# A hybrid block of eight tiles: transposed queries come from products of two tiles at once, and the orders of all engines change

## The edit

- `project` computes only keys and values. `project_q` computes the queries of two tiles, transposed from the start: the rounded weights are the stationary operand and h of both tiles (256 columns) moves. It writes the whole bank GB.
- h_hi and h_lo hold four tiles instead of one. `turn_k` transposes keys alone; `evac_kv` evicts 256 columns of keys and the values; `evac_q` evicts the queries of two tiles at once.
- On ScalarE the table of Exp is loaded first, and the decays' first half stands ahead of the rounding of the weights; ScalarE now rounds the thirds of queries and values, VectorE that of the keys.
- `fill_f` puts four products of ones into the list of TensorE ahead of `project_q(3)`. Some products of ones of the warm-up and of the tail move.
- The constants are regrouped in `c` and `sm`, and two blocks of them go to `pr`; wo goes to the buffer of xs later in the program.
- The lists of TensorE, VectorE, ScalarE and GpSimd are new from end to end.

```diff
-        h_hi = sb("h_hi", [P, D], F32R)
-        h_lo = sb("h_lo", [P, D], F32R)
-        qk = sb("qk", [P, 2, 2 * D])
+        h_hi = sb("h_hi", [P, 4, D], F32R)
+        h_lo = sb("h_lo", [P, 4, D], F32R)
+        kf = sb("kf", [P, 2, D])
...
             def hi_h(n):
                 since(act, p_hT, n + 1)
-                since(act, p_proj, n)
-                act.activation(h_hi[:], p_banks(n)[0][:, 0:D], ACT.Copy).then_inc(p_hi, 1)
-
-            def evac_qkv(n):
+                since(act, p_proj, n - 3)
+                since(act, p_q, (n - 2) // 2)
+                act.activation(h_hi[:, n % 4], p_banks(n)[0][:, 0:D], ACT.Copy).then_inc(p_hi, 1)
+
+            def evac_kv(n):
                 since(act, p_proj, n + 1)
                 since(act, p_turn, n - 1)
                 since(act, p_kl, min(n - 1, OWN))
-                act.activation(qk[:, n % 2], p_banks(n)[1], ACT.Copy).then_inc(p_qk, 1)
+                act.activation(kf[:, n % 2], p_banks(n)[1][:, 0:D], ACT.Copy).then_inc(p_k, 1)
...
-            def evac_qT(n):
-                since(act, p_turn, n + 1)
-                act.activation(qT[:, n], p_banks(n)[1][:, 0:D].rearrange("p (k t) -> p k t", k=KH), ACT.Copy).then_inc(p_qT, 1)
+            def evac_q(n):
+                since(act, p_q, n // 2 + 1)
+                act.activation(qT[:, n - 1:n + 1], GB[:].rearrange("p (k n t) -> p n k t", k=KH, n=2),
+                               ACT.Copy).then_inc(p_qT, 1)
...
-            scaled_weights(1)
             exp_table()
             scaled_weights(2)
+            scaled_weights(0)
             hi_h(0)
-            ternary(1)
+            token_decays()
+            decays(0)
+            hi_h(1)
             ternary(2)
-            token_decays()
-            evac_qkv(0)
-            hi_h(1)
-            decays(0)
-            evac_qT(0)
+            ternary(0)
             hi_h(2)
+            evac_kv(0)
+            evac_kv(1)
             evac_kT(0)
-            evac_qkv(1)
+            evac_kT(1)
             folded_hi(0)
-            evac_qkv(2)
+            evac_kv(2)
+            decays(1)
             hi_h(3)
-            decays(1)
-            evac_kT(1)
+            evac_q(1)
             evac_kT(2)
-            evac_qT(1)
-            evac_qT(2)
             folded_hi(1)
...
+            def fill_f(n):
+                pe.wait_ge(s_blo, 2)
+                for _ in range(n):
+                    pe.matmul(TF[:, D:D + P], ones[:], ones[:], start=True, stop=True)
...
-                for i, to in enumerate((turned[:, 0:D], turned[:, D:2 * D], values[:, D:2 * D])):
+                for i, to in ((1, turned[:, 0:D]), (2, values[:, D:2 * D])):
...
+            def project_q(n):
+                pe.wait_ge(p_hi, n + 1)
+                pe.wait_ge(p_lo, n + 1)
+                pe.wait_ge(p_kT, 1 if n == 1 else n + 1)
+                if n == 1:
+                    pe.wait_ge(s_third, 2)
+                for f in range(KH):
+                    for k in range(KH):
+                        for h in (h_hi, h_lo):
+                            last = pe.matmul(GB[:, D * f:D * f + D], wqkv_t[:, k, P * f:P * f + P],
+                                             h[:, (n - 1) % 4:(n - 1) % 4 + 2, P * k:P * k + P],
+                                             start=(k == 0 and h is h_hi), stop=(k == KH - 1 and h is h_lo))
+                last.then_inc(p_q, 1)
...
             sum_magnitudes(0)
             warm_up(2)
+            turn_h(0)
             warm_up(10)
-            turn_h(0)
             warm_up(4)
-            project(0)
             turn_h(1)
             warm_up(4)
             turn_h(2)
-            turn_qk(0)
-            state_products(0)
+            project(0)
+            project(1)
             sum_magnitudes(1)
-            project(1)
+            turn_k(0)
+            turn_k(1)
             fold(0)
             project(2)
+            state_products(0)
+            turn_k(2)
+            state_products(1)
+            project_q(1)
             turn_h(3)
-            state_products(1)
-            turn_qk(1)
-            turn_qk(2)
             fold(1)
             state_products(2)
             project(3)
             scores(0)
-            turn_qk(3)
+            turn_k(3)
             state_products(3)
+            fill_f(4)
+            project_q(3)
             heads(0)
```

More of the change, by code:

```diff
@@ L450, in _ @@
             root_x(3)
+            biased_x(3)
             norms(4)
-            biased_x(3)
+            decayed_q(6)
+            own_heads(6)
+            keys(0)
             root_b(1)
-            keys(0)
             root_x(4)
@@ L708, in _ @@
             hi_z(0)
+            values_hi()
+            expert_hi(0, 0)
+            evac_kv(4)
+            evac_kT(4)
+            expert_hi(0, 1)
             expert_hi(1, 0)
             expert_hi(1, 1)
-            evac_qkv(4)
-            expert_hi(1, 2)
-            evac_kT(4)
             hi_h(5)
-            evac_qT(4)
-            expert_hi(0, 1)
             squares_o(1)
             hi_z(1)
+            evac_kv(5)
+            evac_kT(5)
+            expert_hi(1, 2)
+            hi_x(0)
+            expert_hi(0, 2)
             mixture_hi()
-            evac_qkv(5)
-            hi_x(0)
             expert_hi(1, 3)
+            gelu_table()
+            expert_hi(0, 3)
             gelu(0, 0)
[L724 to L730, removed]
             hi_z(2)
             squares_o(2)
-            first_share(0)
+            gelu(0, 1)
+            hi_h(6)
+            evac_q(5)
+            tanh(0)
             gelu(0, 2)
             gelu(0, 3)
+            first_share(0)
+            evac_kv(6)
             hi_x(1)
-            evac_qkv(6)
-            tanh(1)
             gelu(1, 0)
@@ L741, in _ @@
             hi_a(0)
-            evac_kT(6)
-            hi_h(7)
-            first_share(1)
             gelu(1, 2)
             gelu(1, 3)
-            evac_qT(6)
+            tanh(1)
+            hi_h(7)
+            evac_kT(6)
+            squares_o(3)
+            first_share(1)
             hi_z(3)
             hi_x(2)
[L750 to L753, removed]
-            hi_a(1)
[L755 to L759, removed]
+            evac_kv(7)
+            gelu(2, 0)
+            evac_kT(7)
+            tanh(2)
+            gelu(2, 1)
+            evac_q(7)
+            hi_b(0)
+            hi_a(1)
             first_share(2)
@@ L784, in _ @@
             hi_b(2)
-            squares_o(6)
+            first_share(4)
             hi_z(6)
             hi_x(5)
+            squares_o(6)
+            gelu(5, 0)
+            squares_o(7)
             hi_a(4)
+            gelu(5, 1)
             tanh(5)
-            gelu(5, 0)
-            first_share(5)
[L792 to L797, removed]
+            hi_z(7)
+            gelu(5, 2)
+            gelu(5, 3)
+            hi_b(3)
+            hi_x(6)
+            first_share(5)
+            gelu(6, 0)
+            gelu(6, 1)
             tanh(6)
-            gelu(5, 3)
-            gelu(6, 0)
             hi_b(4)
             hi_a(5)
-            gelu(6, 1)
             first_share(6)
@@ L1330, in _ @@
             scores(6)
-            turn_x(4)
-            project_k(1)
-            state_b(0)
-            router(4)
+            turn_b(1)
+            mix_out(2)
             project_out(5)
             sums(5)
-            turn_a(3)
+            turn_x(4)
+            state_b(0)
+            project_k(1)
             experts(4, 0)
             experts(4, 1)
+            experts(4, 2)
+            router(4)
+            turn_b(2)
+            inter(6)
+            turn_a(3)
+            experts(4, 3)
             mix_out(3)
-            experts(4, 2)
-            experts(4, 3)
-            inter(6)
-            turn_b(2)
             heads(6)
@@ L1845, in _ @@
             centred(5)
-            expert_lo(0)
+            add_state(4)
             residual_a(0)
-            add_state(4)
-            router_differences()
             stats_x(0)
             mean_x(0)
+            router_differences()
             lo_h(5)
+            expert_lo(0)
             expert_differences(3)
-            expert_lo(1)
-            lo_z(1)
-            norm_x(0)
-            mask(2, 0)
-            lo_x(0)
-            norm_sums(1)
+            norm_x(0)
+            lo_z(1)
+            mask(2, 0)
+            mask(2, 1)
+            norm_sums(1)
+            lo_x(0)
+            centred(6)
+            expert_lo(1)
+            residual_a(1)
             mixture_lo()
-            output_norm()
-            centred(6)
-            residual_a(1)
-            mask(2, 1)
             add_state(5)
+            expert_lo(2)
+            expert_lo(3)
+            stats_x(1)
             logits(0)
+            mean_x(1)
             best(0)
-            expert_lo(2)
+            places(0)
+            numbers(0)
             lead(0)
-            expert_lo(3)
-            places(0)
-            stats_x(1)
-            mean_x(1)
+            norm_x(1)
```

(154 more changed lines are left out.)

405 lines of the change are left out of this document (176 added, 229 removed).

## What the kernel has to compute

```python
x = x + attn_a(layernorm(x))     # attention with a decay, chunks of 128 tokens
x = x + ffn(layernorm(x))        # 8 experts, the best 2 of each token
x = x + attn_b(layernorm(x))     # linear attention with feature maps, chunks of 64
x = x + ffn(layernorm(x))

# attn_a
h = rmsnorm(x, qkv_norm_w)
q, k, v = split(h @ weight_quant(qkv_w).T)          # weights rounded to -1, 0, 1 times a scale
mask = where(t >= s, exp(-s_head * (t - s)), 0)
intra = einsum(einsum(q, k, mask), v)
cross = einsum(q, exp(-s_head * t), S)
S = exp(-s_head * 128) * S + einsum(k, exp(-s_head * (128 - t)), v)
out = rmsnorm(rmsnorm(scale * (intra + cross), norm_w), proj_norm_w) @ weight_quant(proj_w).T
```

## Where the time went without the edit

| | |
|---|---|
| time, median of 3 runs | 179.61 us (178.81 to 181.04) |
| the profiled execution | 178.97 us |
| its span on the slowest core (core 5) | 177.2 us |
| TensorE (PE) busy, share of the span | 167.4 us, 94% |
| VectorE (DVE) busy | 142.5 us, 80% |
| ScalarE (ACT) busy | 86.7 us, 49% |
| GpSimd (POOL) busy | 62.6 us, 35% |
| granted TensorE clock of the slowest core | 1.000 |
| HBM read | 7.96 MB, nearly all in the first 30 us |

### One profiled run, no edit

One profiled execution on the slowest core, in us unless ns is written; L12 is line 12 of the kernel. 1 busy time (PEld: TensorE's weight loads), 2 busy tenths in 40 slices (PEclk: granted clock), 3 DMA queues, 4 the chain that ended last, 5 costly groups with the idle time before them and its releaser, 6 DMA issues.

```text
span 177.2 us, 4296 instructions; the slowest of 8 cores (175.9 to 177.2 us)
## 1 busy us (share of the span) xinstructions
PE 167.4 (94%) x1526; PEld 146.2 (83%) x1526; DVE 142.5 (80%) x411; ACT 86.7 (49%) x216; POOL 62.6 (35%) x95
## 2 busy tenths in 40 slices
PE   7999988599999999999999999999999999999893
PEld 7999976487888888988889889889898877897782
DVE  0698997998999998899899989887876986835480
ACT  2099998856566274455252253243542525232241
POOL 6002559979842415220341246233311431101000
PEclk9999999999999999999999999999999999999999
DMA  5899986000000000000000000000000000000000
GB/s 148 224 297 320 318 307 194 1 4 0 2 4 0 0 6 0 0 0 4 4 2 2 4 0 0 4 0 0 6 0 0 0 0 4 0 4 2 0 0 30
DMA packets 4116, 8.36 MB, mean 47 GB/s; under 512 B 512, under 2 KB 1920, under 8 KB 3840
## 3 DMA queue, kind: packets, MB, share of 16 engines
q1 hardware_dynamic: 4096, 8.10, 15.2%
HBM read 7.96 MB, written 0.13 MB: 46 GB/s over the span
## 4 chain that ended last, share of the span: by engine, by line
PE 75%; issue 10%; DVE 4%; ACT 4%; DMA 3%; POOL 1%; POOLq 0%; SPq 0%; DVEq 0%; ACTq 0%
PE EX L1092 26%; PE KB L1158 7%; PE EX L938 4%; PE TT L1135 3%; PE TT L958 3%; DMA wqkv_f<-in_wqkv 3%; PE S L841 3%; PE GB L899 3%; PE GB L1211 2%; PE TT L1014 2%; PE TT L947 2%; PE TT L982 2%; PE TT L1030 1%; PE GB L907 1%; ACT decay L519 1%
## 5 line engine op out<-in xcount | busy, mean ns | idle before, releaser
L1651 DVE SCALAR_TENSOR_TENSOR wk_n<-hb,gates,wk_n 128x256 f32<-128x256 f32 x56 | 28.0, 501 | 2.7 <-issue 0.3
L611 ACT ACTIVATE hb<-EX 128x512 f32<-128x512 f32 x35 | 20.4, 595 | 17.9 <-PE EX L1092 16.9
L1092 PE MATMUL EX<-we_hi,x_hi 128*128 128x512 f32 x68 | 22.2, 408 | 0.0
L1092 PE MATMUL EX<-we_lo,x_hi 128*128 128x512 f32 x68 | 21.4, 395 | 0.0
L1092 PE MATMUL EX<-we_hi,x_lo 128*128 128x512 f32 x68 | 21.3, 394 | 0.0
L1092 PEld LDWEIGHTS EX<-we_hi,x_lo 128*128 128x128 f32 x68 | 12.8, 188 | 3.1
L1092 PEld LDWEIGHTS EX<-we_lo,x_hi 128*128 128x128 f32 x68 | 12.8, 188 | 3.0
L342 POOL TENSOR_TENSOR rs_f<-mv_f,mhalf 128x1 f32<-128x1 f32 x9 | 5.0, 554 | 23.9 <-DVE mv_f L1562 23.9
L841 PE MATMUL S<-ones 128*128 128x128 f32 x72 | 11.7, 334 | 1.0 <-POOL mhalf L295 1.0
L338 POOL TENSOR_TENSOR r2m<-u,mhalf 128x1 f32<-128x1 f32 x8 | 5.6, 704 | 18.5 <-DVE u L1515 18.5
L1092 PEld LDWEIGHTS EX<-we_hi,x_hi 128*128 128x128 f32 x68 | 11.2, 189 | 1.1
(11 more groups left out here) (310 smaller groups left out, 485.3 us busy)
## 6 DMA issues: line engine op xcount, KB each, us to landing
we_f<-in_wexp SPq DMA_DIRECT2D x2, 1024.0 KB, 13.4
wqkv_f<-in_wqkv SPq DMA_DIRECT2D x2, 384.0 KB, 4.8
rw<-in_rows SPq DMA_DIRECT2D x1, 644.0 KB, 16.1
xs<-in_x SPq DMA_DIRECT2D x1, 640.0 KB, 9.0
sbd<-in_wlast SPq DMA_DIRECT2D x2, 256.0 KB, 6.7
kT<-in_wlast SPq DMA_DIRECT2D x2, 256.0 KB, 7.9
c<-in_cst SPq DMA_DIRECT2D x1, 266.5 KB, 6.3
xs<-in_x SPq DMA_DIRECT2D x1, 256.0 KB, 7.3
```

The lines of the kernel that those rows point to most:

```text
L611: act.activation(hb[:, g, :], EX[:, g % 2, :], ACT.Gelu_apprx_tanh).then_inc(f_gelu, 1)
L1092: last = pe.matmul(EX[:, g % 2, :], h[:, P * k:P * k + P], w[:, k, group(g)], start=(k == 0 and i == 0), stop=(k == KH - 1 and i == 2))
L1651: dve.scalar_tensor_tensor(out=acc[:, e % 2, :], in0=h, scalar=gates[:, e:e + 1], in1=acc[:, (e + 1) % 2, :], op0=ALU.mult, op1=ALU.add).t ...
```

## Timing with the edit

Change in run time: +2.2%.

The changed kernel takes 183.78 us (median; the kernel before 179.61 us in the same runs). The ratio is 1.0223, with a 95% interval of 1.018 to 1.0265: slower by 1.8 to 2.65%, 4.0 us at the ratio's middle. All ratios here are of the fast runs alone, as single runs of any of these kernels came out some per cent longer, so they aren't exactly the quotients of the medians given. The profiled execution took 182.95 us, its longest span is 181.1 us (core 1), against 178.97 and 177.2 us before.

A forecast was written before the change was run, and what follows sets the result against it. The prediction took TensorE to bound the kernel from 46 us on, with waits earlier, most from 29.0 to 35.6 us. Savings of 1.0 + 1.5 + 0.5 = 3.0 us gave 176.6 us from 179.6, between 174.2 and 179.3 us.

The forecast's parts named there:

- The rival that I named: At the start, first products wait for ScalarE's rounding behind 3.5 us of exponentials: 180.5 us or more; 0.04 for slower by over 2%.
- The 1.5 us for ScalarE: TensorE's hole from 29.0 to 35.6 us begins some 2 us earlier through shorter evictions and an earlier table load; 1.5 us kept.
- The 1.0 us for the dropped transposes of queries: On TensorE, two transposes fewer in each of eight tiles save 1.8 us, about 1.0 us behind 40 us, where nothing hides it.
- the 0.5 us for new orders: Between 46 and 170 us, the new orders were counted as saving 0.5 us, with no profile row for them.
- the sum's three terms: 1.0 us for dropped transposes, 1.5 us for the earlier hole, 0.5 us for new orders: 3.0 us saved.

## Looking back

### Why the prediction was wrong

I forecast 176.6 us (174.2 to 179.3); 183.78 us were measured.

**The main cause was missing from my sum.** I counted the change in instructions alone and put the regrouping of the loads at nothing. This regrouping (one load of 192 KB of constants ahead of the norm weights where the identity's 64 KB stood, and another array behind them) costs the kernel about 2.2%. In the unchanged kernel those loads alone gave a ratio of 1.0222 (medians 183.99 us against 180.5), and the changed kernel with only the loads put back nearly as they were took 180.69 us, a ratio of 0.9992 (0.9934 to 1.0049) where it had been 1.0223. With the new loads the row of norm weights lands 8.1 us behind its issue instead of 5.7, the 256 KB of x for tiles 1 and 2 land after 8.8 to 9.8 us instead of 5.9 to 7.3, and the 640 KB for tiles 3 to 7 after 11.8 to 13.0 instead of 8.1 to 9.6 (ranges over eight cores). The row gates the first h: in the changed kernel the chain of waits runs through it on six of eight cores. The 640 KB gate what stands behind tile 3's statistics in VectorE's list: in the unchanged kernel with the new loads the chain runs through them on all eight. This is in line with the runs in which an edit of the engines' lists alone gave little or nothing back. The first scores start at 29.7 us instead of 27.0, and the last heads at 159.0 instead of 155.7 (means over the cores): the delay of the start goes through to the end. I had read the diff's load lines as bookkeeping, wrote no term for them, and didn't look at when the first transpose gets its inputs.

**The rival that I named had the outcome's sign and missed its cause.** It was that the first products wait for a rounding that ScalarE does behind 3.5 us of exponentials, for 180.5 us or more. That the kernel did take more is luck, as this wait didn't occur: on all eight cores, with the new loads as with the old, the first projection starts 0.13 to 0.14 us behind the start of the last transpose ahead of it, with no wait in between. What makes it late (14.5 us with the old loads, 11.9 before) is what the change puts ahead of it, the ones and the transposes of tiles 1 and 2; but the first scores are at 26.5 us, ahead of 27.0, and the ratio is 0.9992: the new order makes up for it. With the opening of all engines' lists put back, the rounding's place among it, and the new loads kept, the time was 184.84 us.

**The idle TensorE and its clock are a second effect of the late row.** The change moves ten products of ones, which filled the wait for the row of norm weights, behind the first transpose, which needs it. TensorE was idle for 3.66 us ahead of that transpose on the slowest core, the granted clock from 12 to 18 us was 0.56 there (0.72 to 0.80 on the other seven), and 14 products of ones, 28 instructions, took 5.27 us. That is the lower level, 1.2 GHz in place of 2.4. The Trainium skill, "TensorE: Matmul & The Clock Gate" (Part 1, what's actually happening), says the clock is gated by recent activity of the array, and the trace agrees: it fell to 0.73 from 10 to 11 us with TensorE idle, stood at 0.50 until 17 us, and was back at 1.00 from 18 us, as the ones ended. Moving the ones back alone changed little (183.57 us, a ratio of 1.0165), as TensorE then idled behind them. With the old loads the same 28 instructions took 3.29 us in the same place, on a core where the row was in time. In the unchanged kernel, with its old loads, the move of the ones alone gave a ratio of 1.018: the first transpose came at 10.6 us there, against 9.6 in the changed kernel with the old loads, and the clock from 12 to 18 us was 0.61 to 0.83 on six of eight cores. Whether the move of the ones costs anything thus hangs on when the first h comes. A second fall, 0.79 from 46 to 54 us on four of eight cores, follows a hole of 1.28 us that ends at 45.7 to 46.9 us on them, where TensorE waits for VectorE; the other four have the same hole and kept 1.00. The four with the fall, the slowest core among them, reach the heads of the own tile at 159.5 us, the others at 158.5 (means). With the old loads four cores still show such a fall (0.72 from 42 to 48 us on cores 0 to 2, and 0.79 from 46 to 54 us on core 6); the kernel before shows none.

**The 1.5 us for ScalarE were 0.5 to 0.7 us, and not all of it kept.** I forecast that a table load in idle time and shorter evictions would bring TensorE's hole at 29 us some 2 us forward, 1.5 of it kept. As forecast, the load of the table is in idle time, and the evictions are 0.38 and 0.59 us. Measured with the old loads, the first scores start 0.5 us earlier than before (26.5 against 27.0) and VectorE's first masked scores, which TensorE waited for in that hole, 0.7 us earlier (27.9 against 28.6). How much of it is ScalarE's doing is not shown: on core 3, with the old loads, the chain from 14.3 to 42.2 us runs through VectorE, and no longer through ScalarE's exponentials.

**The 1.0 us for the dropped transposes of queries and the 0.5 us for new orders didn't reach the end.** The transposes are half as many (0.22 us a tile in place of 0.44). With the old loads the first transpose of the normalized x starts at 42.5 us, 2.1 us earlier than before (44.6). But the first product of the experts starts at 46.1, later than 45.7. These are means over all cores: on cores 3 to 5, which kept their clock, it starts at 45.1 (45.7 before on the same cores), and on cores 0 to 2, whose clock fell here, at 46.5. What stands between, on core 3 with the old loads (timeline of TensorE):

```profile
42.16 0.44 PE L1054 MATMUL TT<-c,wq_n 128*128 128x128 f32 x2 [1.28 <-DVE wq_n L1604]
42.44 0.38 PE L918 MATMUL GB<-c,kf 128*128 128x128 f32 x2
...
43.77 0.61 PE L940 MATMUL KB<-vz,wqkv_f 128*128 128x128 f32 x4
44.13 0.36 PE L931 MATMUL GB<-h_hi,wqkv_t 128*128 128x256 f32 x1
...
45.16 0.63 PE L1116 MATMUL EX<-we_hi,x_hi 128*128 128x512 f32 x2
```

There is first a wait of 1.28 us for VectorE, then the transposes of tile 5's keys, the sums and the output projection of tile 1, the state of tile 5, and the queries of tiles 4 and 5. Before, only tile 5's transposes and that output projection stood here; tile 5's queries and the sums stood ahead of the transposes of x, and the state behind the first experts. So part of the 2.1 us is work moved and not work saved. From there to the heads of the own tile it takes 109.6 us with the old loads (110.0 on cores 3 to 5), and 109.9 us before: on the cores with full clock nothing was gained behind 46 us. They reach these heads at 155.1 us, 0.5 us earlier than before (155.6). VectorE's normalization of x took 1.35 us in its first call there, where it took 0.83 us before and 0.41 us as a median of its eight calls. Which of these takes how much was not tried alone. So the sum's three terms, 3.0 us together, gave nothing that the time shows even without the new loads: a ratio of 0.9992, with an interval of 0.9934 to 1.0049.

What stays open: why the new loads are slow. In the packet records of the trace (own count), packets longer than 0.4 us between 3 and 14 us sum to 25 to 36 us of DMA time on a core before, and 47 to 63 us after; the longest are packets of 1024 B in flight at 7 to 9 us, of 1.4 to 2.4 us. The Trainium skill, "DMA: Bandwidth & Descriptors" (Latency and other measured facts), gives 0.2 us for an access to HBM on average and 2 us at high load. The longest packets here are of that size, though a packet's time is not the access alone, and the kernel before moved more GB/s at that time (224 against 141 in one slice of the profile's page), so a higher load doesn't explain them by itself. The pitch of the rows in memory is excluded by the run with 2644 B in place of 2560 (183.12 us, a ratio of 1.0181), and the 192 KB ahead of the row explain at most a part: with 64 KB there, the changed kernel took 183.18 us (1.013), and the row landed after 7.0 to 8.7 us. Left are the small load (60 columns in place of 39, and another array of it for each core), the order and packet sizes of what is behind the row, and which array is the same on all cores. None of these was tried alone.

### What to carry to other kernels

- In a kernel that waits for its inputs at the start, each load line of a diff is a change of its own. Compare the landing of the first inputs on all cores before anything else; here a row of 128 KB that landed 2.4 us later, and 640 KB of x that landed 3.6 us later, outweighed every saved instruction.
- Products of ones that fill a wait should stand ahead of what waits. Behind a wait of 3.66 us they ran at half the clock for 5.27 us and became a delay of their own; behind one of 0.66 us they took 3.29 us, and the kernel lost nothing. In the unchanged kernel their move alone cost 1.8%.
- When one part, put back, gives nothing, it can still be one of several gates. Do each part alone in the unchanged kernel too: here the loads alone cost as much there (1.0222) as the whole change.

### What the runs showed of the hardware that was not expected

- The same bytes from HBM, cut and ordered otherwise, moved at 189 GB/s in place of 273 from 8 to 12 us on the slowest cores, with 8 cores loading at once. Single packets of 1024 B took up to 2.4 us.
- It differs from core to core in one execution: with the old loads seven rows of the norm weights landed after 5.3 to 6.8 us and one after 6.9; of the two latest (6.8 and 6.9) one core kept TensorE's clock and the other lost it, and that one ended 1.9 us behind the next slowest (178.8 against 176.9 us).
